# First GIN layer of a graph network: gathered rows summed as two fp32r parts, one-hots made by GpSimd

### Which function is being tuned?

```python
h = jnp.maximum(_layernorm(x, axis=-1), 0.0)
agg = segment_sum(h[src], dst, num_segments=n)      # sum over incoming edges
h = h + agg
h = jnp.maximum(h @ W1a + b1a, 0.0)
h = jnp.maximum(h @ W1b + b1b, 0.0)
```

### What does the change do?

In `gin_first` VectorE now writes the gathered rows centred and scaled in one operation; ScalarE clips them and rounds to a high fp32r part, and VectorE subtracts this from the clipped rows for a low part. The one-hots are plain 0/1 and made by GpSimd, after it has copied the tile's keys. TensorE multiplies both parts with each one-hot. GpSimd waits for the scaled rows before it reuses a gather slot, and for the tile's previous sum before it writes the one-hots. Apart from that, the preparation and the counting pass behind it free their semaphores together, with one barrier where there were two.

```diff
-        count_pass(nc, sh, c, dst)
+        count_pass(nc, sh, c, dst, early)
+        nc.clear_and_free_semaphores(early)
+        nc.all_engine_barrier()
...
         gc = sb("gc", [P, 2, W, D])
-        hot = sb("hot", [P, 2, W, T, WP[0]])
+        gc_hi, gc_lo = sb("gc_hi", [P, 2, W, D], F32R), sb("gc_lo", [P, 2, W, D], F32R)
+        hot = sb("hot", [P, 2, W, T, WP[0]], F32R)
...
             @block.gpsimd
...
-                            hold(pool, gath_ready, s + 2, c["pool_passed"])
+                            hold(pool, gath_normed, s + 2, c["pool_passed"])
                         pool.tensor_copy(ix[:, r, :], c["idx"][:, ds((s + 5) * W, W)]).then_inc(ix_ready, 1)
                         hold(pool, ix_ready, s + 6, c["pool_passed"])
                         for w in range(W):
                             pool.indirect_dma_start(xg[:, r, T + w, :], None, x,
...
+                    if live(s + 2):
+                        if live(s):
+                            hold(pool, t_done, s + 1, c["pool_passed"])
+                        pool.tensor_copy(kx[:, p % 2, :], c["key"][:, ds((s + 2) * W, W)]).then_inc(kx_ready, 1)
+                        hold(pool, kx_ready, s + 3, c["pool_passed"])
+                        for w in range(W):
+                            ins = pool.tensor_scalar(hot[:, p % 2, w, :, 0:WP[w]], c["iota"][:, :, 0:WP[w]],
+                                                     kx[:, p % 2, w:w + 1], None, ALU.is_equal)
+                        ins.then_inc(hot_ready, 1)
...
             @block.vector
...
                         for w in range(W):
-                            nc.vector.tensor_scalar(gc[:, p, w, :], xg[:, r2, T + w, :], mean[:, pair, p, T + w:T + w + 1],
-                                                    0.0, ALU.subtract, ALU.max)
-                        for w in range(W):
-                            ins = nc.vector.tensor_scalar(hot[:, p, w, :, 0:WP[w]], c["iota"][:, :, 0:WP[w]],
-                                                          c["key"][:, ds(n * W + w, 1)],
-                                                          rstd[:, pair, p, T + w:T + w + 1], ALU.is_equal, ALU.mult)
-                        ins.then_inc(gath_ready, 1)
+                            ins = nc.vector.tensor_scalar(gc[:, p, w, :], xg[:, r2, T + w, :],
+                                                          mean[:, pair, p, T + w:T + w + 1],
+                                                          rstd[:, pair, p, T + w:T + w + 1], ALU.subtract, ALU.mult)
+                        ins.then_inc(gath_normed, 1)
...
+                    if live(s + 2):
+                        dve.wait_ge(gath_hi, s + 3)
+                        nc.vector.scalar_tensor_tensor(out=gc_lo[:, p, :, :], in0=gc[:, p, :, :], scalar=0.0,
+                                                       in1=f32(gc_hi[:, p, :, :]), op0=ALU.max,
+                                                       op1=ALU.subtract).then_inc(gath_ready, 1)
...
             @block.scalar
...
+                        act.wait_ge(gath_normed, s + 3)
+                        nc.scalar.activation(gc_hi[:, p, :, :], gc[:, p, :, :], ACT.Relu).then_inc(gath_hi, 1)
...
             @block.tensor
...
                         pe.wait_ge(gath_ready, s + 2)
+                        pe.wait_ge(hot_ready, s + 2)
...
                         for w in range(W):
-                            ins = nc.tensor.matmul(windows(psT[q][:, :])[:, :, W0[w]:W0[w] + WP[w]], gc[:, q, w, :],
-                                                   hot[:, q, w, :, 0:WP[w]], start=False, stop=w == W - 1)
+                            for rows in (gc_lo, gc_hi):
+                                ins = nc.tensor.matmul(windows(psT[q][:, :])[:, :, W0[w]:W0[w] + WP[w]],
+                                                       rows[:, q, w, :], hot[:, q, w, :, 0:WP[w]],
+                                                       start=False, stop=w == W - 1 and rows is gc_hi)
```

More of the change, by code:

```diff
@@ L182, in graph_kernel @@
         }
-        prepare(nc, sh, c, tables, src, dst, dict(w1a=w1a, w1b=w1b, w2a=w2a, w2b=w2b, wg1=wg1, wg2=wg2,
+        early = []
+        prepare(nc, sh, c, tables, src, dst, early, dict(w1a=w1a, w1b=w1b, w2a=w2a, w2b=w2b, wg1=wg1, wg2=wg2,
                                                   b1a=b1a, b2a=b2a, b1b_again=b1b, b1b=b1b, b2b=b2b, bg1=bg1, bg2=bg2))
-        count_pass(nc, sh, c, dst)
+        count_pass(nc, sh, c, dst, early)
+        nc.clear_and_free_semaphores(early)
+        nc.all_engine_barrier()
         general_pass(nc, sh, c, tables, "g1", x, tables["sum128"], D, normed=True)
@@ L193, in graph_kernel, with prepare @@
         gcn(nc, sh, c, tables, "c2", tables["g2"], c["wg"][:, 1, :], c["bg2"], out=out, final=True)
-def prepare(nc, sh, c, tables, src, dst, given):
+def prepare(nc, sh, c, tables, src, dst, sems, given):
     S, SB, NB = sh.S, sh.SB, sh.NB
@@ L212, in prepare @@
         ps = lambda name: ctx.enter_context(nc.psum_tensor(name, [P, 512], F32))
-        sems = []
         def sem(name):
@@ L587, in _ @@
                 inverse_root(nc, dve, c, deg, sqdeg, rs0, d, 9 + NB + 7)
-        nc.clear_and_free_semaphores(sems)
-        nc.all_engine_barrier()
 def inverse_root(nc, dve, c, deg, sqdeg, rs0, d, at):
@@ L604, in inverse_root, with count_pass @@
     dve.wait_ge(d, at + 4)
-def count_pass(nc, sh, c, dst):
+def count_pass(nc, sh, c, dst, sems):
     EP, EC = sh.EP, sh.EC
@@ L612, in count_pass, with sem @@
         sb = lambda name, shape, dt=F32: ctx.enter_context(nc.sbuf_tensor(f"n_{name}", shape, dt))
-        sem = lambda name: ctx.enter_context(nc.semaphore(f"n_{name}"))
+        def sem(name):
+            sems.append(nc.alloc_semaphore(f"n_{name}"))
+            return sems[-1]
         dsti = sb("dsti", [EP, EC], I32)
@@ L978, in gin_first @@
         b_done, b_read = sem("b_done"), sem("b_read")
+        gath_normed, gath_hi, hot_ready, kx_ready = sem("gath_normed"), sem("gath_hi"), sem("hot_ready"), sem("kx_ready")
+        kx = sb("kx", [P, 2, W])
         with nc.Block() as block:
```

### Where does the old version spend its time?

One profiled execution on the slowest core, in us unless ns is written; L12 is line 12 of the kernel. 1 busy time (PEld: TensorE's weight loads), 2 busy tenths in 40 slices (PEclk: granted clock), 3 DMA queues, 4 the chain that ended last, 5 costly groups with the idle time before them and its releaser, 6 DMA issues. The chain is left out here.

```text
span 3970.2 us, 99458 instructions
## 1 busy us (share of the span) xinstructions
PE 3668.3 (92%) x24072; PEld 3205.2 (81%) x24172; DVE 3246.4 (82%) x10284; ACT 2760.8 (70%) x6087; POOL 2283.7 (58%) x2607
## 2 busy tenths in 40 slices
PE   2799999999999899999999999988989987888888
PEld 2699999999999788888888888877777776777776
DVE  6899999999999688888888888875666656778777
ACT  0688888888888699999999999985555553222222
POOL 4555555555554544444444444427777776777776
PEclk9999999999999999999999999999999999999999
DMA  1445555454554678787778887766777777999998
GB/s 31 133 161 166 165 163 166 161 168 161 166 164 147 198 248 251 247 250 248 251 247 250 248 250 248 249 200 202 220 217 221 219 218 228 295 289 293 287 285 263
DMA packets 392341, 851.06 MB, mean 214 GB/s; under 512 B 70815, under 2 KB 72228, under 8 KB 392258
## 3 DMA queue, kind: packets, MB, share of 16 engines
q1 hardware_dynamic: 310664, 667.95, 48.3%
q0 software_dynamic: 79360, 181.48, 19.7%
q10 hardware_dynamic: 2266, 1.06, 0.1%
HBM read 542.09 MB, written 308.51 MB: 214 GB/s over the span
## 5 line engine op out<-in xcount | busy, mean ns | idle before, releaser
L1488 POOL DMA_INDIRECT c_gat<-g_rows,c_ix x980 | 963.0, 983 | 368.6 <-issue 261.5
L1247 POOL DMA_INDIRECT b_gat<-h,b_ix x588 | 611.8, 1040 | 273.5 <-POOL b_ix L1244 150.6
L1510 DVE SCALAR_TENSOR_TENSOR c_v<-c_psZ,rsdeg,bg_sb 128x128 f32<-128x128 f32 x1568 | 441.3, 344 | 379.9 <-PE c_psZ L1573 365.7
L1013 POOL DMA_INDIRECT a_xg<-in_x_dram,a_ix x588 | 592.7, 1008 | 274.6 <-POOL a_ix L1010 150.9
L1537 ACT ACTIVATE c_sums<-c_psT 128x512 f32<-128x512 f32 x392 | 234.0, 597 | 644.3 <-PE c_psT L1565 640.6
L1565 PE MATMUL c_psT<-c_hot,c_gat 128*128 128x364 f32 (+5 forms) x2352 | 609.8, 394 | 0.0
L1565 PEld LDWEIGHTS c_psT<-c_hot,c_gat 128*128 128x128 f32 x2352 | 414.7, 190 | 131.3 <-issue 74.7
L47 PE MATMUL a_psB<-w_hi,a_at_lo 128*128 128x256 f32 x1568 | 514.9, 328 | 0.3 <-DVE a_at_lo L1074 0.3
L48 PE MATMUL a_psB<-w_lo,a_at_hi 128*128 128x256 f32 x1568 | 442.0, 282 | 0.0
L49 PE MATMUL a_psB<-w_hi,a_at_hi 128*128 128x256 f32 x1568 | 441.7, 282 | 0.0
L1573 PE MATMUL c_psZ<-wg,c_sums 128*128 128x128 f32 x3136 | 415.2, 276 | 0.0
(11 more groups left out here) (178 smaller groups left out, 9593.2 us busy)
## 6 DMA issues: line engine op xcount, KB each, us to landing
h<-a_hout SPq DMA_DIRECT2D x196, 512.0 KB, 3.1
b_own<-h SPq DMA_DIRECT2D x196, 512.0 KB
c_own<-g_rows SPq DMA_DIRECT2D x392, 256.0 KB
x<-b_xs SPq DMA_DIRECT2D x196, 256.0 KB, 2.0
g_rows<-b_hn SPq DMA_DIRECT2D x196, 256.0 KB, 3.6
g_rows<-c_res SPq DMA_DIRECT2D x196, 256.0 KB
c_xs<-x SPq DMA_DIRECT2D x196, 256.0 KB
a_xg<-in_x_dram SPq DMA_DIRECT2D x195, 256.0 KB, 3.4
```

Of the source, the lines that this page charges most:

```text
L1013: pool.indirect_dma_start(xg[:, r, T + w, :], None, x, bass.IndirectOffsetOnAxis(ap=ix[:, r, w:w + 1], axis=0)).then_inc(gath_loaded[r], 16)
L1247: pool.indirect_dma_start(gat[:, r, w, :], None, h1, bass.IndirectOffsetOnAxis(ap=ix[:, r, w:w + 1], axis=0)).then_inc(gath_loaded[r], 16)
L1488: pool.indirect_dma_start(gat[:, p // 2, k, :], None, g, bass.IndirectOffsetOnAxis(ap=ix[:, here, w:w + 1], axis=0)).then_inc(gath_loaded[ ...
L1510: ins = nc.vector.scalar_tensor_tensor(out=v[:, p, t, :], in0=psZ[p][:, t * D:(t + 1) * D], scalar=c["rsdeg"][:, ds(s * T + t, 1)], in1=bi ...
```

### How fast was the old version?

| What | Value |
|---|---|
| Median of three runs | 3973.41 us |
| The profiled execution, its own time | 3972.0 us |
| Its span in the trace | 3970.2 us |
| First GIN layer, about 110 to 1330 us of the span: PE busy / PEld busy | 1186.98 / 1079.78 us of 1220 |
| The same stretch: DVE / ACT / POOL busy | 1111.91 / 991.91 / 644.40 us |
| The same stretch: granted TensorE clock | 0.99 |
| The same stretch: DMA share | 0.49 |

### What did the forecast say?

GpSimd was to pace the first GIN layer: 4.69 us own work + 0.31 gap + 0.18 key copy + 0.19 gap + 1.2 one-hots = 6.57 us per tile, 0.6 more, 117 us over 196 tiles: 4090 us, range 3938 to 4190.

### Faster or slower?

Run time went up by 9.1%.

The changed kernel takes 4330.51 us (median of four runs, 4329.41 to 4330.85) against 3970.68 us before: a ratio of 1.0908, 95% interval 1.0894 to 1.0921. It is slower by 360 us.

A forecast was written before the change was run, and what follows sets the result against it.

The forecast's parts named there:

- reserve of 1.3 us: First GIN layer: GpSimd's waiting for VectorE's one-hots, 198.1 us over 150 tiles, 1.32 us per tile.
- GpSimd as the new pacemaker: First GIN layer: GpSimd's chain grows to 6.57 us per tile and sets the pace, 117 us over 196 tiles.
- 4.69 us of own work per tile: First GIN layer, GpSimd before the change: 457.2 + 27.6 us busy and 218.6 us gather-issue waits over 150 tiles.
- The price of a one-hot: First GIN layer, on GpSimd: estimated 0.40 us for each one-hot of up to 176 elements, 1.2 us for three.
- The gap of 0.31 us after the last gather: First GIN layer, GpSimd's chain: the change was said to add about 0.31 us per tile there.
- the forecast of 6.57 us per tile: First GIN layer, GpSimd's chain per tile: 4.69 + 0.31 + 0.18 + 0.19 + 1.2 us.
- TensorE's gain: First GIN layer, first transpose to second product matmul: 1.53 us becomes 1.36, saving 0.17 per tile, 33 over 196 tiles.
- VectorE stays inside the period: First GIN layer: VectorE loses three one-hots, gains one subtraction of three gathered blocks, and still fits the period.
- the 5.84 us that the prediction hoped for: First GIN layer: tile period near 5.84 us after TensorE's 0.17 us gain, if nothing else binds.
- the prediction's other side: First GIN layer: one-hots about 0.2 us, gaps vanish, GpSimd fits; 33 us gained, 3940 us; chance of faster 0.22.

### Why was the prediction wrong?

The prediction said 4090 us, 117 us slower than before; the change cost 360 us. The main cause, measured: three one-hots on GpSimd take 2.8 us per tile of the first layer, and the key copy with its gap 0.4 us, where GpSimd had a reserve of 1.3 us. Each tile therefore lasts 900 / 114.5 = 7.9 us instead of 6.0, 196 times. With the one-hots put back on VectorE and the split sum kept, the kernel took 4049.6 us instead of 4330.5; with the one-hots left on GpSimd and the sum in plain fp32 again, it took 4266.9.

- **GpSimd as the new pacemaker: right.** The prediction counted 4.69 us of own work per tile and only 1.32 us of waiting, and said that the one-hots would use this up. After the change GpSimd waits 1.5 us in 900 for any other engine, and TensorE waits for its one-hots.
- **The price of a one-hot: the step that failed.** The prediction took 0.40 us each, 1.2 us per tile, although the one comparable row, a selection of 128 elements on GpSimd, had taken 0.53 us and argued for more. Alone, a one-hot of 176 columns takes 0.71 us; in the layer the three took 317.6 us over 114.5 tiles, 2.8 us. This one term is 1.6 us too small. The others together were 0.3 us too large. The gap of 0.31 us after the last gather did not occur; the row that it was taken from showed a wait for VectorE. The index copy took 0.315 us instead of 0.184, and the gathers a little less. With 2.8 us in the sum, the forecast of 6.57 us per tile would have been 8.2, against 7.9 measured. (Rounding 6.57 - 6.0 = 0.57 us up to 0.6 added about 5 us to the forecast, which does not matter.)
- **What the price was made of.** Of the 1.6 us, 0.9 are GpSimd's own price: three times 0.71 us instead of 0.40. The other 0.6 us come with VectorE's work: the same one-hot took 1.31 us beside VectorE's subtractions of two SBUF tiles and 1.22 us beside its conversions, but 0.70 us beside statistics or subtractions from PSUM. The one-hots of the layer that ran beside no such subtraction or conversion took 0.74 us. The prediction had no term for this. The Trainium skill, SBUF — State Buffer, section "Who interferes with whom", says that VectorE with two SBUF inputs, or in a mode that uses two ports, contends with a GpSimd instruction that reads SBUF. The measurement agrees for the subtraction. The conversion collided too, but no run here shows in which mode it ran.
- **TensorE's gain: right, and worth nothing.** From the first transpose to the second product matmul the prediction had 1.36 us per tile, from the second layer, instead of 1.53. At full clock it is 1.37 us. The engine that gained it then stood idle.
- **"VectorE stays inside the period": not tested at the short period.** In the changed kernel VectorE was busy 658 of 900 us, but at 7.9 us per tile. The split gives it a subtraction of 0.55 us. With the one-hots put back on it, VectorE was busy 860 of 900 us and paced the layer at 6.38 us per tile, 80 us over the kernel before. Without them an estimate from that run is 6.10 - 3 x 0.30 = 5.2 us of work, less than the 5.84 us that the prediction hoped for. So the prediction's other side, 33 us gained once GpSimd fits in, stays open: no run had the one-hots off VectorE and GpSimd within the period.
- **The lower clock was not on the path.** The granted clock was 0.92 in the layer. Idling alone does not tell why: with the sum in plain fp32, TensorE idled 169 us of the 900, in waits of 1.4 us on average, at 1.00; here it idled 156 us, in waits of 2.0 us on average. Whether the longer waits made the difference was not tested. GpSimd, which set the pace, waited for TensorE 1.5 us in 900. With six more matmuls per tile the clock went back to 1.00, and the time rose by 31 us: the one-hots took 3.1 us per tile instead of 2.8, as the second of the three then ran nearly all the time beside VectorE's subtractions and conversion, 1.42 us instead of 1.02.

### What carries over to other kernels?

Before work moves to an engine, count that engine's whole chain per tile, with the gaps inside it, and subtract it from the period: what is left, here 1.3 us, is all that the work may cost. Price the work by a measurement on that engine, or by the dearest comparable row, not by what the old engine took: the same one-hot is 0.30 us on VectorE and 0.71 us on GpSimd alone. And a gain on the busiest engine counts only up to the next one: TensorE at 6.0 us per tile stood just above VectorE with 5.6, and with the one-hots on VectorE the 0.17 us that the split saved on one engine cost 0.5 us on the other.

### What did the runs show of the hardware?

- A GpSimd one-hot of 176 columns takes 0.71 us and of 88 columns 0.48 us: by these two points some 0.25 us and 2.6 ns per column. From fp32 to fp32 instead of fp16 to fp32r, comparing or adding, 176 columns took the same. VectorE makes the same one-hot in 0.30 us, so GpSimd takes 2.3 times as long. The Trainium skill, GPSIMD Engine Reference, section 4.1 "Engine selection", puts operations with one input on GpSimd at roughly line rate. At this size the measurement differs.
- Which VectorE operation runs beside it decides more than how busy VectorE is: a one-hot took 0.70 us beside statistics that filled the whole time, and 1.31 us beside subtractions of two SBUF tiles that filled 6.64 of 7.84 us.
- Giving an idle TensorE more work made the kernel slower by 31 us without TensorE being on the path: a one-hot of each tile on GpSimd then ran beside VectorE's colliding operations for longer.
